# Both subtractions of a softplus on GpSimd, and a state-space front one state earlier

## The chip, the cores and the metric

One core of one Trainium2 chip runs the kernel. The metric is the device time of one execution in microseconds (us); the median of three runs of the kernel before is 1999.67 us (1996.06 to 2000.34).

## The reference

The input x holds 64 sequences of 64 tokens of width 128. Six layers follow each other, each on a layer norm of x and added back to it: cross attention with a feed-forward part, a state-space layer, a mixture of experts, cross attention, local and global attention, a second mixture of experts. The change is in the state-space layer:

```python
x_in, res = split(x @ in_proj_w + in_proj_b)        # 256 + 256 columns
xc = silu(conv_b + sum(shift(x_in, k) * conv_w[k] for k in range(4)))
d_raw, Bm, Cm = split(xc @ x_proj_w + x_proj_b)     # 16 columns each
delta = softplus(d_raw @ dt_proj_w + dt_proj_b)
A = -exp(A_log)                                     # 256 x 16
h[t] = exp(delta[t] * A) * h[t-1] + (delta[t] * xc[t]) * Bm[t]   # 16 states
y[t] = sum over the states of h[t] * Cm[t]
out = ((y + xc * D_skip) * silu(res)) @ out_proj_w + out_proj_b
```

The softplus is computed as max(z, ln(w) - ((w - 1) - e)), with z the argument, e = exp(min(z, 30)) and w = 1 + e rounded; (w - 1) - e, called the excess, is what the rounding of w added, and taking it off keeps small values exact. These are the two subtractions of the title: (w - 1) - e, and ln(w) less that.

## The kernel before

The program is written by hand, engine by engine: each engine has its own stream of instructions in a fixed order, and counters (semaphores) make one wait for another. Nothing is scheduled by a planner. The state-space stage (`mamba`) cuts the 4096 tokens into 8 chunks of 512 (8 sequences). The 256 inner channels lie on the partitions in two halves, the 512 tokens along the free axis. A chunk is one pass over the 16 states n. For each state:

- TensorE broadcasts row n of B (L1220) and of C (L1224) over the partitions, each into one PSUM bank.
- ScalarE computes the decay exp(delta * A) of the next state (L1303, two halves, four buffers) and copies the broadcast C to SBUF (`Cb`, L1321, two buffers).
- VectorE multiplies u = delta * xc with B (L1394, into PSUM) and runs the recurrence as a scan (L1401), two halves each; the scan writes `hs` (two buffers).
- GpSimd multiplies `hs` with C (L1460, `hC`, two buffers, "the product with C").
- TensorE adds `hC` into the sum over the states with an identity matrix (L1208), two states later.

What one chunk needs before its first state, its front, is computed during the chunk before it, spread over its states: after its work for state n each engine looks into a table of its own (`run_slots`) and runs the steps that stand there for n, with the flag False for the next chunk (front) and True for the chunk before (its end). The front's steps in order: norm of x on GpSimd (L1420, L1422, into `mxn`), transposes on TensorE (L1136, `turn`) and their copy on ScalarE (`evacuate`), projections, convolution taps and silu, the projections to B, C and d_raw, a split of B and C into three bf16 parts shared by ScalarE and GpSimd, and the softplus: `clip` (VectorE L1342), exponential and 1 + e (ScalarE L1285, L1287), `excess` (VectorE L1349), logarithm (ScalarE L1291), ln(w) less the excess (VectorE L1355) and the maximum with z (L1359, both in `deltas`), then u on GpSimd (L1447, `inputs`). The end's steps: `gate` on VectorE at slot 1 (L1366, waits for the last sum of the chunk before), `gated` on GpSimd, the output projection on TensorE and `finish` on VectorE (adds to x and takes its statistics, L1373 and L252). The front of chunk 0 stands ahead of the loop.

SyncE's queue and the DMA queues carry nothing of this stage. ScalarE loads a table when it goes from exponential to logarithm or silu and back (ACT_TABLE_LOAD in the trace). The tiles `sp_e`, `sp_w`, `sp_c` and `zc` hold e, w, the excess and ln(w); `sp_w` and `sp_c` serve the end's gate as well.

Of the kernel before, what the change touches and what calls it, by code (L numbers as in the profile page):

```python
# [63 lines left out]
def build(nc, src, out):  # L64
    with ExitStack() as ctx:
# [1030 lines left out]
        def mamba(feed):  # L1096
# [24 lines left out]
            def is_last(c):  # L1121
                return isinstance(c, int) and c == CHUNKS - 1
# [9 lines left out]
            def tensor(pe):  # L1132
# [58 lines left out]
                def sres_free(c, q):  # L1191
                    pe.wait_ge(Z["sres_ready"], c + 1)

                table = {2: [(False, turn)],
                         3: [(False, lambda c, q: project(c, q, (0, 1)))],
                         4: [(False, lambda c, q: project(c, q, (2, 3)))],
                         5: [(False, sres_free), (True, lambda c, q: project_out(c, q, (0, 1)))],
                         6: [(True, lambda c, q: project_out(c, q, (2, 3))), conv((1, 0))],
                         7: [conv((1, 1), (1, 2))], 8: [conv((1, 3), (0, 0))], 9: [conv((0, 1), (0, 2))],
                         10: [conv((0, 3))], 11: [(False, project_x)], 12: [(False, project_dt)]}  # L1200

                def add_up(c, n):

# [39 lines left out]
            def scalar(act):  # L1243
# [44 lines left out]

                def logarithm(c, q):
                    act.wait_ge(Z["w_ready"], c + 1)  # L1290
                    nc.scalar.activation(zc[:].rearrange("p m n -> p (m n)"), sp_w[:].rearrange("p m n -> p (m n)"),  # L1291
                                         ACT.Ln).then_inc(Z["ln_ready"], 1)

                front = ((2, evacuate), (3, x_in), (4, res), (10, x_conv), (11, d_raw), (12, split), (13, exponential),
                         (13, logarithm))
                table = {}
                for n, step in front:
# [36 lines left out]
            def vector(dve):  # L1334
# [8 lines left out]
                                                       ALU.min)  # L1343
                    last.then_inc(Z["zc_ready"], 1)

                def excess(c, q):
                    dve.wait_ge(Z["w_ready"], c + 1)
                    w, e, o = (x[:].rearrange("p m n -> p (m n)") for x in (sp_w, sp_e, sp_c))
                    nc.vector.scalar_tensor_tensor(o, w, -1.0, e, ALU.add, ALU.subtract).then_inc(Z["excess_ready"], 1)  # L1349

                def deltas(c, q):
                    dve.wait_ge(Z["ln_ready"], c + 1)
                    dve.wait_ge(Z["excess_ready"], c + 1)
                    for m in range(HALVES):
                        nc.vector.tensor_tensor(sp_w[:, m, :], zc[:, m, :], sp_c[:, m, :], ALU.subtract  # L1355
                                                ).then_inc(Z["less_ready"], 1)
                    for m in range(HALVES):
                        dve.wait_ge(Z["less_ready"], HALVES * c + m + 1)
                        last = nc.vector.scalar_tensor_tensor(delta[:, q, m, :], PS[:, B_DT[m], :], dtb[:, m:m + 1],  # L1359
                                                              sp_w[:, m, :], ALU.add, ALU.max)  # L1360
                    last.then_inc(Z["delta_ready"], 1)
# [14 lines left out]
                    for k in range(TPC):  # L1376
                        take_stats(X, TPC * c + k)

                front = ((12, clip), (13, excess), (14, deltas))
                table = {}  # L1380
                for n, step in front:
                    table.setdefault(n, []).append((False, step))
                table[LAG - 1] = [(True, gate)]
                table[6] = [(True, finish)]

                def chunk(c, q):
                    for n in range(DSTATE):
# [26 lines left out]
            def gpsimd(pool):  # L1414
                def norms(c, q):
                    x = X[:, bass.ds(TPC * c, TPC), :]
                    per_row = lambda v: v[:, bass.ds(c + 2, 1), 1, :].rearrange("p a k -> p (a k)").unsqueeze(
                        2).to_broadcast([P, TPC, D])
                    pool.wait_ge(s("F_moments"), c + 3)
                    nc.gpsimd.tensor_tensor(mxn[:], x, per_row(fmean), ALU.subtract)  # L1420
                    pool.drain()
                    nc.gpsimd.tensor_tensor(mxn[:], mxn[:], per_row(frstd), ALU.mult).then_inc(Z["xn_ready"], 1)  # L1422

                def gated(c, q):
                    pool.wait_ge(Z["yt_ready"], c + 1)
                    flat = lambda x: x.rearrange("p m n -> p (m n)")
                    nc.gpsimd.tensor_tensor(flat(yg[:]), flat(yt[:]), flat(sres[:, q, :, :]), ALU.mult
                                            ).then_inc(Z["yg_ready"], 1)

                def split1(c, q):  # L1430
                    pool.drain()
                    pool.wait_ge(Z["bcv_ready"], c + 1)
                    nc.gpsimd.tensor_tensor(bcr[:], bcv[0:BC3, :], bc16[:, q, :], ALU.subtract
                                            ).then_inc(Z["bcr_ready"], 1)
                    pool.drain()

                def split2(c, q):
                    pool.drain()
                    pool.wait_ge(Z["bct_ready"], c + 1)
                    nc.gpsimd.tensor_tensor(bc16[64:96, q, :], bcr[64:96, :], bct[64:96, :], ALU.subtract  # L1440
                                            ).then_inc(Z["bc3_ready"], 1)
                    pool.drain()

                def inputs(c, q):
                    pool.wait_ge(Z["delta_ready"], c + 1)
                    flat = lambda x: x[:, q, :, :].rearrange("p m n -> p (m n)")
                    nc.gpsimd.tensor_tensor(flat(u), flat(delta), flat(xc), ALU.mult).then_inc(Z["u_ready"], 1)  # L1447

                front = ((11, split1), (12, split2), (14, inputs))
                table = {n: [(False, step)] for n, step in front}  # L1450
                table[0] = [(False, norms)]
                table[LAG - 1] = [(True, gated)]

                def chunk(c, q):
                    for n in range(DSTATE):
                        pool.wait_ge(Z["cb_ready"], DSTATE * c + n + 1)
                        pool.wait_ge(Z["h_ready"], HALVES * DSTATE * c + HALVES * (n + 1))
                        if n >= NX or not is_first(c):
                            pool.wait_ge(Z["hC_used"], DSTATE * c + n - NX + 1)
                        nc.gpsimd.tensor_tensor(hC[:, n % NX, :, :], hs[:, n % NH, :, :],  # L1460
                                                Cb[:, n % 2, :].unsqueeze(1).to_broadcast([P, HALVES, CHUNK]),
                                                ALU.mult).then_inc(Z["hC_ready"], 1)
                        run_slots(table, n, c, q)

                nc.gpsimd.memset(xpad[:, :, :, 0:PAD], 0.0).then_inc(Z["pads_ready"], 1)
                norms(0, 0)
                feed["scale_shift"](pool, CHUNKS - 1)
                for _, step in front:
                    step(0, 0)
                chunks(pool, chunk)  # L1470
                gated(CHUNKS - 1, (CHUNKS - 1) % 2)

# [717 lines left out]
```

## Time and profile before

| | value |
|---|---|
| median of three runs | 1999.67 us (1996.06 to 2000.34) |
| the profiled execution | 1995.71 us, span 1993.4 us |
| busy, share of the span | TensorE 82%, VectorE 67%, ScalarE 49%, GpSimd 39% |
| state-space stage | about 440 to 990 us of the span |
| GpSimd, 128 products with C (L1460) | 303.8 us busy, 161.6 us idle ahead of them |
| VectorE, 256 scans (L1401) | 297.3 us busy |
| VectorE, first subtraction in the loop (L1349) | 7 times, 2.98 us each |
| VectorE, second subtraction in the loop (L1355) | 14 halves, 1.74 us each |
| ScalarE's decays (L1303) wait for delta | 7 times, 40.1 us in total |

The span runs from the first instruction to the last of the profiled execution; the launch around it is the rest of its time. A slice is a 40th of the span, 49.8 us. A timeline row gives the start, the duration of what it merges (xN instructions in a row), engine, line, operation, the tiles and their shapes, and in brackets how long the engine had been idle ahead of it and what ended the wait. Where consecutive instructions overlap, their durations add up to a little more than the time between their starts. The granted clock of TensorE is given as a share of 2.4 GHz.

### The profile page before, as it was taken

Reading aid. Unit: us, or ns where it says so; the run is one execution under the profiler, and the core shown is the slowest. Engines: PE = TensorE matmul, PEld = TensorE weight load, DVE = VectorE, ACT = ScalarE, POOL = GpSimd, SP = SyncE. Lnnn points to the kernel's source line nnn. Section 1 sums busy time; section 2 is a strip of 40 time slices with the busy share of each in tenths; the row PEclk is TensorE's granted clock in tenths of the full one; section 3 lists DMA queues with packets and bytes.
Section 4 is the critical chain, followed back from the end, with each engine's and each line's share of the span. In section 5 each row is a group of like instructions: output and inputs, shape, how many; then the busy total and the mean of one; then the engine's idle time right before and its main releaser. Section 6 shows DMA issues by size and latency. Waiting matters only on the chain.

```text
span 1993.4 us, 55966 instructions
## 1 busy us (share of the span) xinstructions
PE 1632.2 (82%) x20443; PEld 1089.7 (55%) x20475; DVE 1338.7 (67%) x2809; ACT 969.2 (49%) x2251; POOL 774.9 (39%) x541
## 2 busy tenths in 40 slices
PE   4999997748878977887647889399999799997685
PEld 3777775513333432333246789267666566665675
DVE  5666666858999999999873444555555456667423
ACT  2555556647576666756324556144343233332443
POOL 0111114536676766676556635011111023232543
PEclk9999998979888988988958999699999899996798
DMA  5000030000000000000012222300001200000224
GB/s 138 18 13 16 16 103 1 1 0 0 0 1 1 0 0 0 0 0 0 0 46 71 73 59 56 98 16 15 13 16 42 68 2 0 0 0 18 69 60 115
DMA packets 91575, 57.17 MB, mean 29 GB/s; under 512 B 15880, under 2 KB 85379, under 8 KB 91456
## 3 DMA queue, kind: packets, MB, share of 16 engines
q1 hardware_dynamic: 80128, 40.87, 7.9%
q0 software_dynamic: 7168, 12.71, 2.0%
q10 hardware_dynamic: 4160, 2.10, 0.4%
q8 instruction: 63, 1.03, 0.2%
q14 instruction: 56, 0.46, 0.1%
HBM read 38.71 MB, written 19.01 MB: 29 GB/s over the span
## 4 chain that ended last, share of the span: by engine, by line
PE 60%; issue 11%; DVE 10%; POOL 5%; ACT 4%; DMA 3%; POOLq 3%; SPq 3%; DVEq 2%; ACTq 0%
PE PS L492 7%; PE PS L1208 6%; PE PS L529 4%; PE PS L1638 4%; PE PS L497 3%; PE PS L1627 3%; PE PS L536 3%; PE PS L519 3%; PE PS L1154 2%; DVE hs L1401 2%; PE PS L450 2%; POOL rows_by_expert L1898 2%; PE PS L546 2%; PE PS L393 2%; PE PS L470 2%
## 5 line engine op out<-in xcount | busy, mean ns | idle before, releaser
L841 POOL TENSOR_TENSOR qexp<-qT,mask 128x512 f32<-128x512 f32 (+1 forms) x96 | 127.3, 1326 | 718.6 <-DVE qT L638 458.4
L1460 POOL TENSOR_TENSOR hC<-hs,Cb 128x1024 f32<-128x1024 f32 x128 | 303.8, 2375 | 161.6 <-DVE hs L1401 116.0
L1401 DVE TENSOR_TENSOR_SCAN hs<-dA,PS 128x512 f32<-128x512 f32 x256 | 297.3, 1202 | 0.0
L1208 PE MATMUL PS<-hC,ident 128*128 128x512 f32 x512 | 270.5, 655 | 11.6 <-POOL hC L1460 9.0
L650 DVE TENSOR_REDUCE negm<-PS 128x8 bf16<-128x1024 f32 (+1 forms) x160 | 194.9, 1218 | 56.8 <-PE PS L450 53.2
L1303 ACT ACTIVATE dA<-delta,Aneg 128x504 f32<-128x504 f32 x256 | 167.9, 705 | 41.9 <-DVE delta L1359 41.4
L801 ACT ACTIVATE pT<-PS 128x512 f32<-128x512 f32 x192 | 107.5, 595 | 164.4 <-PE PS L497 103.0
L1394 DVE TENSOR_TENSOR PS<-u,PS 128x512 f32<-128x512 f32 x256 | 163.4, 683 | 16.5 <-PE PS L1220 13.7
L1208 PEld LDWEIGHTS PS<-hC,ident 128*128 128x128 f32 x512 | 104.0, 208 | 124.2 <-issue 100.5
L1638 PE MATMUL PS<-E_W,hT 128*128 x1024 | 142.3, 283 | 14.0 <-issue 11.3
L492 PE MATMUL PS<-qexp,kT 32*128 32x256 f32 x1024 | 145.0, 400 | 3.8 <-ACT pT L798 1.6
L1627 PE MATMUL PS<-exT,wcur 128*128 128x128 f32 x1024 | 143.1, 286 | 4.3 <-DVE wcur L1851 2.5
L1690 ACT ACTIVATE hT<-PS,wcur 128x128 f32<-128x128 f32 x512 | 145.2, 373 | 1.2 <-PE PS L1627 1.0
L1638 PEld LDWEIGHTS PS<-E_W,hT 128*128 128x128 f32 x1024 | 127.4, 196 | 22.2 <-issue 22.1
L798 ACT ACTIVATE pT<-PS,kb 128x256 f32<-128x256 f32 x256 | 100.3, 474 | 71.9 <-PE PS L497 71.9
L1627 PEld LDWEIGHTS PS<-exT,wcur 128*128 128x128 f32 x1024 | 131.6, 201 | 6.5 <-ACT exT L1682 3.7
L1321 ACT ACTIVATE Cb<-PS 128x512 f32<-128x512 f32 x128 | 75.3, 588 | 115.3 <-PE PS L1224 84.6
L1898 POOL DMA_INDIRECT rows_by_expert<-XN,idx_g x96 | 93.4, 972 | 80.2 <-DVE idx_g L1781 51.6
L1682 ACT ACTIVATE exT<-PS 128x128 f32<-128x128 f32 x128 | 35.5, 277 | 171.6 <-PE PS L1619 171.6
L1863 DVE TENSOR_TENSOR ysb<-PS,b2b 128x128 f32<-128x128 f32 x128 | 37.4, 292 | 114.5 <-PE PS L1638 101.6
L643 DVE CAST qexp<-qexp 128x512 bf16<-128x512 f32 (+1 forms) x96 | 49.6, 516 | 91.9 <-POOL qexp L841 91.9
L1220 PE MATMUL PS<-bc,sel 96*128 96x512 bf16 x128 | 54.5, 425 | 67.7 <-DVE PS L1394 57.2
(281 smaller groups left out, 3389.9 us busy)
## 6 DMA issues: line engine op xcount, KB each, us to landing
xin<-rows_by_expert SPq DMA_DIRECT2D x128, 65.0 KB
ctxb<-in_ctx SPq DMA_DIRECT2D x64, 128.0 KB, 2.1
E_W<-in_ffn_W SPq DMA_DIRECT2D x32, 256.0 KB, 5.6
yb<-rows_by_token_U SPq DMA_DIRECT2D x16, 256.0 KB, 4.8
rows_by_expert<-zrows SPq DMA_DIRECT2D x32, 65.0 KB
X<-in_x ACTq DMA_DIRECT2D x4, 512.0 KB, 6.7
yb<-rows_by_token_V SPq DMA_DIRECT2D x8, 256.0 KB, 4.3
out<-X SPq DMA_DIRECT2D x8, 256.0 KB, 3.9
```

Source lines behind the costliest of these rows:

```text
L492: nc.tensor.matmul(PS[:, B_ST + i, b * 256:(b + 1) * 256], kT[rows, p, b * CTX:(b + 1) * CTX], qexp[rows, p, b * 256:(b + 1) * 256], start ...
L650: nc.vector.tensor_reduce(m, sc, AX_X, ALU.max, negate=True).then_inc(Z["negm_ready"], 1)
L841: nc.gpsimd.tensor_tensor(qexp[:, p, 0:QN].rearrange("p (b h q) -> p b h q", b=BPT, h=HG), qT[:, p, :].rearrange("p (b q) -> p b q", b=BPT ...
L1208: last = nc.tensor.matmul(PS[:, B_Y[m], :], ident[:], hC[:, n % NX, m, :], start=n == 0, stop=n == DSTATE - 1)
L1303: last = nc.scalar.activation(dA[:, g % NA, m, :, 1:], delta[:, q, m, :].rearrange("p (b q) -> p b q", q=SEQ)[:, :, 1:], ACT.Exp, scale=An ...
L1394: nc.vector.tensor_tensor(PS[:, B_X + m, :], u[:, q, m, :], PS[:, B_B, :], ALU.mult).then_inc(Z["bx_ready"], 1)
L1401: nc.vector.tensor_tensor_scan(hs[:, n % NH, m, :], dA[:, n % NA, m, :, :].rearrange("p b q -> p (b q)"), PS[:, B_X + m, :], 0.0, ALU.mult ...
L1460: nc.gpsimd.tensor_tensor(hC[:, n % NX, :, :], hs[:, n % NH, :, :], Cb[:, n % 2, :].unsqueeze(1).to_broadcast([P, HALVES, CHUNK]), ALU.mul ...
L1627: last = nc.tensor.matmul(PS[:, B_UP[q % NW], f * P:(f + 1) * P], wcur[:, q % NW, f * P:(f + 1) * P], exT[:, q % 2, :], start=True, stop=True)
L1638: last = nc.tensor.matmul(PS[:, B_DN[q % 2], 0:D], hT[:, q % NW, f, :], E_W2[:, bass.ds(e, 1), f, :].rearrange("p a d -> p (a d)"), start= ...
L1690: last = nc.scalar.activation(hT[:, q % NW, f, :], PS[:, B_UP[q % NW], f * P:(f + 1) * P], ACT.Relu if m == "U" else ACT.Gelu, bias=wcur[: ...
L1898: pool.indirect_dma_start(xs, bass.IndirectOffsetOnAxis(idx_g[:, g, c, k:k + 1], 0), XN[:, g, c, k, :], None).then_inc(Z[f"scat{g % 2}"], 16)
```

## The change

`excess` and the subtraction in `deltas` leave VectorE. ScalarE computes w - 1 with a copy and a bias, ahead of the logarithm; GpSimd takes e from it and then the result from ln(w), two operations of 128x1024 with a drain behind each, both at slot 13 behind the product with C of state 13, and the split, the steps ahead of the logarithm and the end's `finish` all stand one slot earlier in each engine's table. The logarithm, `deltas` and `inputs` stay at 13, 14 and 14; `gate` and `gated` stay at 1. The norm of the next chunk moves from behind the product with C of state 0 to ahead of it.

```diff
--- before.py
+++ after.py
@@ -1191,13 +1191,13 @@
                 def sres_free(c, q):
                     pe.wait_ge(Z["sres_ready"], c + 1)
 
-                table = {2: [(False, turn)],
-                         3: [(False, lambda c, q: project(c, q, (0, 1)))],
-                         4: [(False, lambda c, q: project(c, q, (2, 3)))],
-                         5: [(False, sres_free), (True, lambda c, q: project_out(c, q, (0, 1)))],
-                         6: [(True, lambda c, q: project_out(c, q, (2, 3))), conv((1, 0))],
-                         7: [conv((1, 1), (1, 2))], 8: [conv((1, 3), (0, 0))], 9: [conv((0, 1), (0, 2))],
-                         10: [conv((0, 3))], 11: [(False, project_x)], 12: [(False, project_dt)]}
+                table = {1: [(False, turn)],
+                         2: [(False, lambda c, q: project(c, q, (0, 1)))],
+                         3: [(False, lambda c, q: project(c, q, (2, 3)))],
+                         4: [(False, sres_free), (True, lambda c, q: project_out(c, q, (0, 1)))],
+                         5: [(True, lambda c, q: project_out(c, q, (2, 3))), conv((1, 0))],
+                         6: [conv((1, 1), (1, 2))], 7: [conv((1, 3), (0, 0))], 8: [conv((0, 1), (0, 2))],
+                         9: [conv((0, 3))], 10: [(False, project_x)], 11: [(False, project_dt)]}
 
                 def add_up(c, n):
 
@@ -1288,10 +1288,11 @@
 
                 def logarithm(c, q):
                     act.wait_ge(Z["w_ready"], c + 1)
-                    nc.scalar.activation(zc[:].rearrange("p m n -> p (m n)"), sp_w[:].rearrange("p m n -> p (m n)"),
-                                         ACT.Ln).then_inc(Z["ln_ready"], 1)
-
-                front = ((2, evacuate), (3, x_in), (4, res), (10, x_conv), (11, d_raw), (12, split), (13, exponential),
+                    zf, wf, cf = (x[:].rearrange("p m n -> p (m n)") for x in (zc, sp_w, sp_c))
+                    nc.scalar.activation(cf, wf, ACT.Copy, bias=-1.0).then_inc(Z["excess_ready"], 1)
+                    nc.scalar.activation(zf, wf, ACT.Ln).then_inc(Z["ln_ready"], 1)
+
+                front = ((1, evacuate), (2, x_in), (3, res), (9, x_conv), (10, d_raw), (11, split), (12, exponential),
                          (13, logarithm))
                 table = {}
                 for n, step in front:
@@ -1343,19 +1344,9 @@
                                                        ALU.min)
                     last.then_inc(Z["zc_ready"], 1)
 
-                def excess(c, q):
-                    dve.wait_ge(Z["w_ready"], c + 1)
-                    w, e, o = (x[:].rearrange("p m n -> p (m n)") for x in (sp_w, sp_e, sp_c))
-                    nc.vector.scalar_tensor_tensor(o, w, -1.0, e, ALU.add, ALU.subtract).then_inc(Z["excess_ready"], 1)
-
                 def deltas(c, q):
-                    dve.wait_ge(Z["ln_ready"], c + 1)
-                    dve.wait_ge(Z["excess_ready"], c + 1)
+                    dve.wait_ge(Z["less_ready"], c + 1)
                     for m in range(HALVES):
-                        nc.vector.tensor_tensor(sp_w[:, m, :], zc[:, m, :], sp_c[:, m, :], ALU.subtract
-                                                ).then_inc(Z["less_ready"], 1)
-                    for m in range(HALVES):
-                        dve.wait_ge(Z["less_ready"], HALVES * c + m + 1)
                         last = nc.vector.scalar_tensor_tensor(delta[:, q, m, :], PS[:, B_DT[m], :], dtb[:, m:m + 1],
                                                               sp_w[:, m, :], ALU.add, ALU.max)
                     last.then_inc(Z["delta_ready"], 1)
@@ -1376,12 +1367,12 @@
                     for k in range(TPC):
                         take_stats(X, TPC * c + k)
 
-                front = ((12, clip), (13, excess), (14, deltas))
+                front = ((11, clip), (14, deltas))
                 table = {}
                 for n, step in front:
                     table.setdefault(n, []).append((False, step))
                 table[LAG - 1] = [(True, gate)]
-                table[6] = [(True, finish)]
+                table[5] = [(True, finish)]
 
                 def chunk(c, q):
                     for n in range(DSTATE):
@@ -1441,17 +1432,33 @@
                                             ).then_inc(Z["bc3_ready"], 1)
                     pool.drain()
 
+                def excess(c, q):
+                    pool.wait_ge(Z["excess_ready"], c + 1)
+                    e, o = (x[:].rearrange("p m n -> p (m n)") for x in (sp_e, sp_c))
+                    nc.gpsimd.tensor_tensor(o, o, e, ALU.subtract)
+                    pool.drain()
+
+                def less(c, q):
+                    pool.drain()
+                    pool.wait_ge(Z["ln_ready"], c + 1)
+                    w, z, o = (x[:].rearrange("p m n -> p (m n)") for x in (sp_w, zc, sp_c))
+                    nc.gpsimd.tensor_tensor(w, z, o, ALU.subtract).then_inc(Z["less_ready"], 1)
+                    pool.drain()
+
                 def inputs(c, q):
                     pool.wait_ge(Z["delta_ready"], c + 1)
                     flat = lambda x: x[:, q, :, :].rearrange("p m n -> p (m n)")
                     nc.gpsimd.tensor_tensor(flat(u), flat(delta), flat(xc), ALU.mult).then_inc(Z["u_ready"], 1)
 
-                front = ((11, split1), (12, split2), (14, inputs))
-                table = {n: [(False, step)] for n, step in front}
-                table[0] = [(False, norms)]
+                front = ((10, split1), (11, split2), (13, excess), (13, less), (14, inputs))
+                table = {}
+                for n, step in front:
+                    table.setdefault(n, []).append((False, step))
                 table[LAG - 1] = [(True, gated)]
 
                 def chunk(c, q):
+                    if not is_last(c):
+                        norms(c + 1, 1 - q)
                     for n in range(DSTATE):
                         pool.wait_ge(Z["cb_ready"], DSTATE * c + n + 1)
                         pool.wait_ge(Z["h_ready"], HALVES * DSTATE * c + HALVES * (n + 1))
```

## Rows read from the trace of the kernel before

**Rows 1.** Page, VectorE's line of the 40 slices (busy tenths):

```profile
DVE  5666666858999999999873444555555456667423
```

**Rows 2.** Windows, two chunks: busy us of PE, PEld, DVE, ACT, POOL; PEclk, DMA, GB/s

```profile
648.04:716.73 68.69, 57.64 (x152) 24.75 (x151) 66.95 (x79) 46.29 (x69) 46.97 (x22) 0.90 0.00 0
...
785.42:855.79 70.37, 58.63 (x151) 24.74 (x150) 67.17 (x79) 46.29 (x69) 46.96 (x22) 0.89 0.00 0
```

**Rows 3.** Timeline of VectorE, states 12 to 1 (start us, us, engine, line, operation):

```profile
624.83 1.29 DVE L1394 TENSOR_TENSOR PS<-u,PS 128x512 f32<-128x512 f32 x2 [0.22 <-PE PS L1220]
...
629.58 1.28 DVE L1394 TENSOR_TENSOR PS<-u,PS 128x512 f32<-128x512 f32 x2
...
633.59 3.01 DVE L1349 SCALAR_TENSOR_TENSOR sp_c<-sp_w,sp_e 128x1024 f32<-128x1024 f32 x1 [0.49 <-ACT sp_w L1287]
636.52 1.28 DVE L1394 TENSOR_TENSOR PS<-u,PS 128x512 f32<-128x512 f32 x2
...
639.96 3.41 DVE L1355 TENSOR_TENSOR sp_w<-zc,sp_c 128x512 f32<-128x512 f32 x2
643.29 1.40 DVE L1359 SCALAR_TENSOR_TENSOR delta<-PS,dtb,sp_w 128x512 f32<-128x512 f32 x2
644.61 1.28 DVE L1394 TENSOR_TENSOR PS<-u,PS 128x512 f32<-128x512 f32 x2
...
648.04 1.26 DVE L1394 TENSOR_TENSOR PS<-u,PS 128x512 f32<-128x512 f32 x2
...
654.88 1.37 DVE L1366 SCALAR_TENSOR_TENSOR sp_w<-xc,Dskip,PS 128x512 f32<-128x512 f32 x2
```

**Rows 4.** Timeline of VectorE ahead of the first chunk:

```profile
431.73 1.22 DVE L1349 SCALAR_TENSOR_TENSOR sp_c<-sp_w,sp_e 128x1024 f32<-128x1024 f32 x1 [2.27 <-ACT sp_w L1287]
...
435.31 1.40 DVE L1359 SCALAR_TENSOR_TENSOR delta<-PS,dtb,sp_w 128x512 f32<-128x512 f32 x2
```

**Rows 5.** Timeline of GpSimd, the same chunk's end and the next one's begin:

```profile
633.17 2.34 POOL L1460 TENSOR_TENSOR hC<-hs,Cb 128x1024 f32<-128x1024 f32 x1 [0.50 <-DVE hs L1401]
640.11 2.71 POOL L1460 TENSOR_TENSOR hC<-hs,Cb 128x1024 f32<-128x1024 f32 x1 [4.60 <-DVE hs L1401]
644.76 2.36 POOL L1447 TENSOR_TENSOR u<-delta,xc 128x1024 f32<-128x1024 f32 x1 [1.95 <-DVE delta L1359]
...
655.26 1.04 POOL L1422 TENSOR_TENSOR mxn<-mxn,frstd 128x512 f32<-128x512 f32 x1 [0.21 <-issue]
```

**Rows 6.** Timeline of ScalarE, slots 12 to 14 of that chunk:

```profile
628.43 0.63 ACT L1279 ACTIVATE bc<-bcr 32x512 bf16<-32x512 f32 x1 [1.64 <-POOL bcr L1433]
...
632.50 1.06 ACT L1287 ACTIVATE sp_w<-sp_e 128x1024 f32<-128x1024 f32 x1
633.57 1.28 ACT L1291 ACT_TABLE_LOAD   x1
634.86 1.06 ACT L1291 ACTIVATE zc<-sp_w 128x1024 f32<-128x1024 f32 x1
...
637.23 1.32 ACT L1303 ACTIVATE dA<-delta,Aneg 128x504 f32<-128x504 f32 x2
638.46 0.57 ACT L1321 ACTIVATE Cb<-PS 128x512 f32<-128x512 f32 x1
```

**Rows 7.** Timeline of TensorE: transposes and sum in three chunks:

```profile
447.50 1.11 PE L1136 MATMUL PS<-ident,mxn 128*128 128x128 f32 x4 [2.45 <-POOL mxn L1422]
448.41 3.62 PE L1208 MATMUL PS<-hC,ident 128*128 128x512 f32 x4
...
656.35 0.66 PE L1136 MATMUL PS<-ident,mxn 128*128 128x128 f32 x4 [2.66 <-POOL mxn L1422]
656.85 1.88 PE L1208 MATMUL PS<-hC,ident 128*128 128x512 f32 x4
...
793.73 0.66 PE L1136 MATMUL PS<-ident,mxn 128*128 128x128 f32 x4 [2.96 <-POOL mxn L1422]
794.22 3.04 PE L1208 MATMUL PS<-hC,ident 128*128 128x512 f32 x4
```

## The prediction

> **What bounds the kernel now.** I read the slices of the page first: VectorE is at eight to nine tenths and more through the state-space stage (440 to 990 us of the span) and nowhere else for so long [rows 1], so an edit there is worth what it does to VectorE's queue. The windows come next: a chunk that also carries the next chunk's front takes 68.69 us, VectorE busy for 66.95 of it, GpSimd for 46.97; one of them took 70.37 [rows 2]. Seven of the eight chunks carry a front. Then VectorE's timeline around states 12 to 15. I call D(n) the start of VectorE's product of u with B for state n (L1394); two neighbours without anything between them are 3.43 us apart (644.61 to 648.04). The front breaks this pace: D(12) to D(13) 4.75, D(13) to D(14) 6.94, D(14) to D(15) 8.09 [rows 3]. In the last two gaps stand the two subtractions that go. The first (L1349) adds 6.94 - 3.43 = 3.51 us, 0.49 of it a wait for ScalarE; the second (L1355) holds VectorE from 639.96 to 643.29, 3.33 us. Together 6.84 us a chunk.
>
> **The change, part by part.** All times below are counted from D(13).
>
> Removed from VectorE: these 6.84 us. Both instructions are this long because GpSimd runs beside them: with GpSimd idle the first took 1.22 us [rows 4], in the loop 3.01, and the product with C that overlaps the second took 2.71 us in place of 2.34 to 2.36 [rows 3, 5]. No VectorE instruction that stays between D(13) and D(0) of the next chunk reads two SBUF tensors, so I count no such loss after.
>
> Added to GpSimd: two 128x1024 subtractions at slot 13, behind the product with C of state 13. No subtraction of this size is in the trace; the nearest rows are GpSimd's multiplication of u, the same shape, 2.36 us, and the contended 2.71 [rows 5]. I take 2.36. Nothing excludes a faster one, but no row is. Between two dependent GpSimd operations with a drain lie 0.21 us [rows 5].
>
> When does the second subtraction end? The product of state 13 starts at 633.17, 3.59 after D(13), and ends 5.93 after it [rows 3, 5]. Then 2.36 + 0.21 + 2.36 gives 10.86. Are ScalarE's inputs there? All steps up to the split move forward by one state, the exponential and the add of 1 too; the logarithm stays at 13. Before, the split starts 3.60 after D(12) (628.43 against 624.83) and the add of 1 ends at 633.56, 8.73 after D(12) [rows 3, 6]. After, this hangs on D(11), and D(13) is 4.75 (the clip, now behind state 11) + 3.43 = 8.18 behind D(11); so the add ends at 0.55. Behind it come a decay (1.32), a copy of C (0.57), the new copy with bias -1 (1.06, as the add of 1), the table load (1.28) and the logarithm (1.06): at most 5.29, so it ends by 5.84 [rows 6]. GpSimd wants it at 5.93 + 2.57 = 8.50: ScalarE has 2.7 us to spare, and its new copy of 1.06 costs nothing. If it did come late, what it is late beyond 2.7 would go on VectorE directly.
>
> So the delta step on VectorE, which could begin at 3.43 + 3.44 = 6.87 (D(14) and then the 3.44 from 636.52 to 639.96), waits until 10.86: 4.0 us of new idle time in place of 6.84 of work. Gain so far 2.84 us a chunk. Behind that waiting instruction stand D(15) and its scan on VectorE; TensorE's broadcast for state 15 and ScalarE's first decay of the next chunk wait too, as they did before.
>
> What is late next: the delta step takes 1.32 (643.29 to 644.61), so D(15) = 12.18 and D(0) could follow at 15.61. GpSimd, held up by the subtractions, does product 14 from 11.05 to 13.4, then u until 15.77; D(0) needs u, so 15.85: 0.24 lost. Product 15 then runs until 18.15, and the norm, now ahead of product 0, takes 2.29 more (two operations of 1.04 and 0.21 between): ready at 20.4 [rows 5]. The transposes on TensorE, now in slot 1, wait for it, and behind them in TensorE's queue is the sum for state 15, which the gate on VectorE needs. At full clock 0.5 + 1.88 from 20.4 [rows 7]: 22.8. The gate could begin at 15.85 + 2 x 3.42 = 22.69: 0.1 to 0.2 lost, with the wait's own latency. Bounds of this step: -0.1 (the norm early enough) to 2.4 (below). The GpSimd product 0 ends at 22.75, while the scan that needs its buffer starts about 24: free. That is what hides the norm's move; if it were 1.3 us later, that scan would wait.
>
> The shift of the other front steps: TensorE's, ScalarE's and VectorE's steps keep their order and their distances, each one state earlier, as do their waits; the finish with its statistics (from 6 to 5) costs VectorE the same. I put this at 0, between -0.5 and +0.5 a chunk: states 2 to 11 are near TensorE's own pace. No DMA is issued or moved in this stage.
>
> Per chunk: 6.84 - 4.0 - 0.24 - 0.15 = 2.45 us; seven fronts in the loop, 17.2. The eighth front stands ahead of the loop with nothing beside it. There, from the first subtraction at 431.73 to the delta step at 435.31 it is 3.58 us [rows 4]; after, copy 1.06 + 2.36 + 0.21 + 2.36 = 6.0: 2.4 lost. In chunk 0 the norm for chunk 1 now lies beside u, and the transposes no longer wait 2.45 us for it [rows 7]; that ends in a TensorE stretch at half speed either way. I take 1 of a possible 0 to 4. Sum: 17.2 - 2.4 + 1 = 15.8.
>
> TensorE's clock is the open term. Two idle stretches of TensorE stay in the after: about 3.9 us ahead of state 15's second broadcast (from D(14) + 1.3 and a broadcast, 5.1, to the copy of C behind the logarithm, a table load and a decay, 9.0), and about 2.7 ahead of the transposes (from two broadcasts behind D(0) + 1.3, 17.7, to 20.4). Before, a wait of 2.66 us ahead of the transposes was followed by a sum of 1.88 us, one of 2.96 by a sum of 3.04 [rows 7], the time of a sum partly at 1.2 GHz in place of 2.4; that chunk is the one of 70.37, 1.68 longer [rows 2], and one more of the chunks 1 to 6 shows the same. After, such a drop delays the sum that the gate waits for, by 3.04 - 1.88 = 1.2, and about 0.3 follows: 1.5 a chunk. I expect it in four of these six: 4 x 1.5 less the two drops that are in the time already, 2 x 1.68, is 2.6. Gain 15.8 - 2.6 = 13.2.
>
> The Trainium skill (GPSIMD Engine Reference, "When to use GPSIMD") gives elementwise work to VectorE and calls GpSimd about twice as slow on two inputs. The rows agree for an engine alone, 1.22 against 2.36. At that lone price for both, VectorE would get back only 0.49 + 2 x 1.22 = 2.9 a chunk for 4.4 of new waits, and the kernel would lose 1.5 x 7 + 2.4 = 13 us; what is removed here, though, holds VectorE for 3.01 and 3.33 [rows 3].
>
> **Rivals.** (a) Clock, mild: the drop in all six chunks, at 1.5 up to 2.9 (1.2 at the gate and the 1.68 of before in full), and nothing won in chunk 0: 17.2 - 2.4 + 3.4 - 9 = 9 down to 17.2 - 2.4 + 3.4 - 17.4 = 1. For it: the wait ahead of the transposes lies close to those that were followed by a drop. Against: four of the six escaped. Time 1991 to 1999.
> (b) Clock, hard, the slower side: TensorE still at 1.2 GHz when the norm is ready. Then transposes (1.11) and sum (3.62) end at 25.1 [rows 7] and the gate starts 2.4 late, and state 3's broadcast, behind a projection at half speed, costs another 1.7: 4.1 a chunk. It decides from (17.2 - 2.4 + 3.4) / 4.1 = 4.4, that is from five of the six chunks on; in all six the kernel is 6 us slower, 2006. For it: chunk 0 shows just these durations. Against: after the long idle stretch TensorE is at work nearly without break for some ten us before the transposes, and before, the six transposes of the later chunks all ran at 2.4 GHz.
> (c) The subtractions cost 2.71 each, as the contended product: 0.7 more idle time a chunk, 13.2 - 4.9: a gain of 8, 1991.
> (d) No drop at all and the stall in chunk 0 gone: 17.2 - 2.4 + 4 + 3.4 = 22: 1977.
>
> **Numbers.** The profiled execution took 1995.71 us (span 1993.4); the median of the three runs is 1999.67, with 1996 as the lowest and 2000 as the highest. The gain of 13 goes on the median: 1987. Forecast (gain 9 to 18) 0.42; (c) 0.09; (d) 0.06; (a) 0.22, half of it under 4 us; (b) or another loss 0.21, of which 0.05 stays within 4 us. About 0.2%, 4 us, is what a measurement of this kernel can tell. Faster 0.42 + 0.09 + 0.06 + 0.11 = 0.68, same 0.16, slower 0.16. The range reaches from (d) to no gain: 1977 to 2000.
>
> **What would show it.** Right: no L1349 or L1355 on VectorE, the delta step waiting about 4 us for GpSimd in seven chunks, chunks near 66.3 us, GpSimd some 4.7 us busier a chunk, two subtractions of 2.36 back to back. Wrong: the delta step waiting for ScalarE; a wait of VectorE's gate for TensorE of more than 1 us in most chunks; the granted clock at 1.2 GHz under the transposes; GpSimd subtractions over 2.7 us.

## The result, and the profile after

The kernel after takes 1989.44 us in the median of six runs (1985.21 to 1993.06), the kernel before in the same job 2000.01 (1996.06 to 2002.37): a ratio of 0.9948, 95% interval 0.9931 to 0.9965. It is faster by 10.6 us; 13 were forecast. The profiled execution of after took 1990.37 us, its span 1988.5.

The page of the kernel after: engines, VectorE's slices and the queue that carries instructions (packets, MB, share), to be held against [rows 1]. VectorE has 46.5 us less work, GpSimd 35.9 more, and the slices of the state-space stage are no longer full:

```profile
PE 1633.8 (82%) x20443; PEld 1091.6 (55%) x20475; DVE 1292.2 (65%) x2785; ACT 975.9 (49%) x2259; POOL 810.8 (41%) x557
...
DVE  5666665849888988999773434655555456667423
...
q14 instruction: 67, 0.55, 0.1%
```

Windows of two chunks of after, from delta step to delta step (columns as in [rows 2]). VectorE is busy for 61 us where it was 67, yet a chunk is only 0.1 to 0.4 us shorter than the 68.69 of before: the work that left it became idle time.

```profile
502.15:570.70 68.55, 57.88 (x150) 24.76 (x150) 60.97 (x75) 47.11 (x69) 51.29 (x24) 0.92 0.00 1
639.11:707.49 68.38, 57.75 (x151) 24.99 (x150) 60.85 (x75) 47.12 (x69) 51.34 (x24) 0.92 0.00 0
```

Timeline of VectorE in after, state 14 to the gate of the next chunk (the counterpart of [rows 3]): three idle times, for GpSimd's subtraction, for u, and at the gate for TensorE's sum.

```profile
494.69 1.27 DVE L1385 TENSOR_TENSOR PS<-u,PS 128x512 f32<-128x512 f32 x2
495.87 2.32 DVE L1392 TENSOR_TENSOR_SCAN hs<-dA,PS 128x512 f32<-128x512 f32 x2
502.15 1.41 DVE L1350 SCALAR_TENSOR_TENSOR delta<-PS,dtb,sp_w 128x512 f32<-128x512 f32 x2 [3.96 <-POOL sp_w L1445]
503.48 1.28 DVE L1385 TENSOR_TENSOR PS<-u,PS 128x512 f32<-128x512 f32 x2
...
507.17 1.29 DVE L1385 TENSOR_TENSOR PS<-u,PS 128x512 f32<-128x512 f32 x2 [0.18 <-POOL u L1451]
...
516.35 1.41 DVE L1357 SCALAR_TENSOR_TENSOR sp_w<-xc,Dskip,PS 128x512 f32<-128x512 f32 x2 [2.24 <-PE PS L1208]
```

Timeline of GpSimd in after over the same stretch ([rows 5] of before): the two subtractions back to back, and the norm that ends at 511.73.

```profile
497.23 2.34 POOL L1438 TENSOR_TENSOR sp_c<-sp_c,sp_e 128x1024 f32<-128x1024 f32 x1
499.77 2.34 POOL L1445 TENSOR_TENSOR sp_w<-zc,sp_c 128x1024 f32<-128x1024 f32 x1 [0.21 <-issue]
502.36 2.36 POOL L1467 TENSOR_TENSOR hC<-hs,Cb 128x1024 f32<-128x1024 f32 x1 [0.24 <-issue]
504.67 2.37 POOL L1451 TENSOR_TENSOR u<-delta,xc 128x1024 f32<-128x1024 f32 x1
...
510.69 1.04 POOL L1413 TENSOR_TENSOR mxn<-mxn,frstd 128x512 f32<-128x512 f32 x1 [0.22 <-issue]
```

Timeline of TensorE in after, the transposes and the sum behind them. These are the durations of the half-speed row in [rows 7], and the granted clock is 0.50 in both stretches, where it was 1.00 in those of 656.35 and 656.85; before, no later chunk's transposes took more than 0.66.

```profile
511.79 1.11 PE L1136 MATMUL PS<-ident,mxn 128*128 128x128 f32 x4 [2.66 <-POOL mxn L1413]
512.69 3.62 PE L1208 MATMUL PS<-hC,ident 128*128 128x512 f32 x4
```

In chunks 3 and 5 the gate does not wait. Something else stands there, which no step of the prediction has. VectorE's timeline in after, state 14 to the gate, chunk 3 (`issue`: nothing that the profile shows was waited for):

```profile
639.11 1.41 DVE L1350 SCALAR_TENSOR_TENSOR delta<-PS,dtb,sp_w 128x512 f32<-128x512 f32 x2 [3.92 <-POOL sp_w L1445]
...
645.00 0.69 DVE L1385 TENSOR_TENSOR PS<-u,PS 128x512 f32<-128x512 f32 x1 [1.04 <-POOL u L1451]
647.29 0.70 DVE L1385 TENSOR_TENSOR PS<-u,PS 128x512 f32<-128x512 f32 x1 [1.60 <-issue]
...
653.55 1.38 DVE L1357 SCALAR_TENSOR_TENSOR sp_w<-xc,Dskip,PS 128x512 f32<-128x512 f32 x2
```

The loop over chunks runs over pairs (1, 2), (3, 4), (5, 6): chunks 3 and 5 begin at a turn of the loop. In the stretch 639 to 657 the instruction queue moved three packets of 8 KB.

This table has, for each kernel run, the time from each delta step to the next (us, from VectorE's timeline; column c is about chunk c). The ratio of each kernel is to before as timed beside it.

| kernel | 0 | 1 | 2 | 3 | 4 | 5 | 6 | ratio to before [95%] |
|---|---|---|---|---|---|---|---|---|
| before | 68.90 | 70.38 | 68.70 | 68.69 | 68.69 | 70.37 | 68.69 | 1 |
| after | 63.28 | 68.55 | 68.41 | 68.38 | 68.28 | 68.27 | 68.27 | 0.9948 [0.9931, 0.9965] |
| subtractions only | 66.05 | 67.83 | 68.01 | 71.17 | 68.00 | 71.58 | 68.75 | 0.9983 [0.9968, 0.9998] |
| norm only | 65.79 | 69.94 | 68.25 | 68.25 | 68.25 | 68.25 | 68.26 | 0.9968 [0.9951, 0.9986] |
| front and norm only | 64.24 | 66.28 | 67.92 | 66.23 | 67.85 | 67.92 | 67.92 | 0.9909 [0.9895, 0.9923] |
| after, sum first | 63.41 | 65.33 | 65.50 | 67.63 | 65.50 | 67.86 | 65.50 | 0.9905 [0.9884, 0.9925] |
| after, TensorE kept busy | 62.56 | 66.84 | 68.02 | 68.66 | 65.81 | 68.73 | 66.93 | 0.9932 [0.9914, 0.9949] |
| sum first, loop written out | 63.74 | 65.23 | 65.24 | 65.23 | 65.23 | 65.22 | 65.25 | 0.9854 [0.9835, 0.9874] |
| sum first, eight drains | 62.29 | 65.33 | 65.51 | 65.44 | 65.50 | 65.46 | 65.50 | 0.9870 [0.9846, 0.9893] |
| after, eight drains | 63.39 | 68.61 | 68.44 | 68.34 | 68.31 | 68.28 | 68.27 | 0.9936 [0.9911, 0.9961] |
| front only, sum first | 63.38 | 65.62 | 65.57 | 65.57 | 65.56 | 65.56 | 65.56 | 0.9850 [0.9826, 0.9874] |
| second subtraction on GpSimd, sum first | 60.92 | 63.67 | 63.84 | 67.49 | 63.84 | 66.82 | 63.85 | 0.9833 [0.9814, 0.9853] |
| the same, eight drains | 60.59 | 63.67 | 63.85 | 63.78 | 63.83 | 63.77 | 63.85 | 0.9801 [0.9772, 0.9829] |

### The profile page after: what moved, and what is told of

Its sections match the earlier page's. It is cut to its first block, busy times and chain, and to the rows that moved or that the text cites. A ratio compares the mean times of both kernels' runs of the same rounds, so it can differ in the third digit from the quotient of the medians.

```text
span 1988.5 us, 55970 instructions
## 1 busy us (share of the span) xinstructions
PE 1633.8 (82%) x20443; PEld 1091.6 (55%) x20475; DVE 1292.2 (65%) x2785; ACT 975.9 (49%) x2259; POOL 810.8 (41%) x557
## 4 chain that ended last, share of the span: by engine, by line
PE 61%; issue 10%; DVE 8%; POOL 6%; POOLq 5%; DMA 3%; ACT 3%; SPq 2%; DVEq 2%; ACTq 0%
PE PS L492 7%; PE PS L1208 6%; PE PS L1645 4%; PE PS L529 4%; PE PS L1634 4%; PE PS L497 4%; PE PS L536 3%; PE PS L519 3%; PE PS L1154 2%; PE PS L450 2%; PE PS L546 2%; POOL rows_by_expert L1905 2%; POOL hC L1467 2%; PE PS L393 2%; PE PS L470 2%
## 5 line engine op out<-in xcount | busy, mean ns | idle before, releaser
L1208 PE MATMUL PS<-hC,ident 128*128 128x512 f32 x512 | 265.8, 645 | 10.8 <-POOL hC L1467 7.9
L1915 POOL DMA_INDIRECT rows_by_token_U<-ysb,xin x80 | 80.0, 1000 | 75.2 <-DVE ysb L1874 70.2
```

The costliest lines, as they stand in the source:

```text
L1208: last = nc.tensor.matmul(PS[:, B_Y[m], :], ident[:], hC[:, n % NX, m, :], start=n == 0, stop=n == DSTATE - 1)
```

## The experiments

### Which part of the change pays

The kernel after, its steps put back into their old slots and the norm back behind the product with C; both subtractions stay on GpSimd:

```diff
-front = ((11, clip), (14, deltas))                  # VectorE, the other engines alike
+front = ((12, clip), (14, deltas))
```

> Only the subtractions go to GpSimd; every front step and the norm stand where they stood before. Theory 1 (the gate's new wait of 2.0 us comes from TensorE's queue: the sum of state 15 stands behind the transposes, which wait for the norm): here the sum of state 15 has no transposes ahead of it, so the gate does not wait; the delta step waits 4 us as in the changed kernel, ScalarE's logarithm ending about 1 us ahead of the second subtraction; a chunk takes 68.69 - 2.6 = 66.1 us, the whole kernel about 16 us less than before, near 1984. Theory 2 (the cost is the clock at 1.2 GHz, wherever the transposes stand): states 2 and 3 of each chunk lose the 1.7 us that two chunks of the kernel before lost, and the kernel ends near 1990, as the changed one.

The kernel before, its front one state earlier and its norm ahead; both subtractions stay on VectorE:

```diff
-front = ((12, clip), (13, excess), (14, deltas))    # VectorE, the other engines alike
+front = ((11, clip), (13, excess), (14, deltas))
```

> Only the front moves one state earlier and the norm ahead of the product of state 0; both subtractions stay on VectorE. Theory 1: the gate waits about 2 us in every chunk, the wait of 0.5 us ahead of the first subtraction goes, chunk 0 loses its stall of about 3 us; sum 6 x 1.5 - 3 - 3.4 (the two drops of before): 0 to 6 us slower than before, 2000 to 2006. Theory 2: the clock is back ahead of the transposes as in the kernel before, since the idle stretches are those of before; no wait at the gate over 0.3 us, 5 to 7 us faster than before, 1994.

The kernel before, with the norm alone moved:

```diff
-table[0] = [(False, norms)]
+if not is_last(c):
+    norms(c + 1, 1 - q)         # ahead of the 16 products with C
```

> The kernel before with one edit: the norm of the next chunk ahead of the product with C of state 0. Both subtractions on VectorE, every slot as before. Theory 1 (the gain of the earlier front comes from the exponential being done one state earlier): the norm alone brings what chunk 0 loses to its late front (2 to 4 us) and the two chunks of 70.37 (3.4 us), and leaves 68.7 in the others: 1992. Theory 2 (the gain comes from the transposes no longer waiting for the norm): most of the 18 us of the front's edit are here, periods near 66.3 to 67: 1982.

Measured: the subtractions alone 1995.43 us beside 1997.18, the front with its norm 1980.15 beside 1997.18, the norm alone 1994.43 beside 2000.66. The part that the change is named after brings a sixth of a per cent; the part that looks like tidying brings 17 us by itself, more than the whole change. Both forecasts for each of the two missed it. The norm is 6 of these 17, near the 1992 of its theory 1: the table shows 3 in chunk 0, 2 in chunk 5 and 0.4 in each other one. The rest, some 11, comes when the front is also one state earlier; the earlier front without the norm was not run. Timelines of VectorE, then of GpSimd, in the kernel with the front alone, states 13 and 14:

```profile
627.83 1.19 DVE L1349 SCALAR_TENSOR_TENSOR sp_c<-sp_w,sp_e 128x1024 f32<-128x1024 f32 x1
...
632.39 3.41 DVE L1355 TENSOR_TENSOR sp_w<-zc,sp_c 128x512 f32<-128x512 f32 x2
...
627.99 3.25 POOL L1461 TENSOR_TENSOR hC<-hs,Cb 128x1024 f32<-128x1024 f32 x1 [1.06 <-DVE hs L1401]
632.54 2.71 POOL L1461 TENSOR_TENSOR hC<-hs,Cb 128x1024 f32<-128x1024 f32 x1 [1.31 <-DVE hs L1401]
```

The first subtraction takes 1.19 us, not 3.01. Before, it waited 0.49 us for ScalarE, GpSimd's product of state 13 had started 0.42 us ahead of it, and it ended 1.09 us behind that product's end (633.17 + 2.34 = 635.51; 633.59 + 3.01 = 636.60) [rows 3, 5]. With ScalarE one state ahead there is no wait, the subtraction starts 0.16 us ahead of the product, and it is the product that takes 3.25 in place of 2.36, which delays nobody here. D(13) to D(14) falls from 6.94 to 4.54. The second subtraction, half by half, shows the same: its first half (128x512) starts 0.15 us ahead of the product of state 14 and takes 0.66, its second half starts behind it and takes 2.83. The Trainium skill (SBUF — State Buffer, "Who interferes with whom") says that a VectorE instruction with two SBUF inputs contends with a GpSimd instruction that reads SBUF, that the ports they share are an exclusive lock, and that issue order decides which of the two blocks. These rows agree, on both sides. The prediction called the subtraction long "because GpSimd runs beside" it, and did not ask which of the two starts first.

Not every chunk keeps these 2.4 us. Chunks 1 and 3 take 66.28 and 66.23, 2 less than elsewhere with the norm alone (68.25); in chunks 2, 4, 5 and 6, at 67.85 to 67.92, the gate waits 1.61 to 2.02 for a sum of 3.09 to 3.44 us, 1.88 at 2.4 GHz. So theory 1 had the gate's wait right in four chunks, though both subtractions are on VectorE here.

With the subtractions alone the delta step waits 3.92 to 3.98, as in after, chunk 0 gets the forecast gain (68.90 to 66.05), and the other chunks do not. VectorE's, then TensorE's timeline of that kernel, chunk 1:

```profile
520.19 1.29 DVE L1385 TENSOR_TENSOR PS<-u,PS 128x512 f32<-128x512 f32 x2 [0.99 <-PE PS L1220]
...
515.87 1.01 PE L1136 MATMUL PS<-ident,mxn 128*128 128x128 f32 x4 [2.97 <-POOL mxn L1413]
516.67 3.27 PE L1208 MATMUL PS<-hC,ident 128*128 128x512 f32 x4
```

Transposes and sum run mostly at 1.2 GHz (0.66 and 1.88 at 2.4), and the broadcast behind them makes state 3 wait 0.99 and the next ones 0.34 to 0.38 each: about 2 us, as in after, at another place. Chunks 3 and 5 lose 3.2 and 3.6 more at the loop's turn.

### Is it the clock that makes the gate wait?

The sum of state 15 goes ahead of the transposes in TensorE's queue (`run_slots` runs the transposes):

```diff
-run_slots(table, n, c, q)
+if n != 1:
+    run_slots(table, n, c, q)
 if n >= LAG:
     add_up(c, n - LAG)
 elif not is_first(c):
     add_up(c - 1, DSTATE + n - LAG)
+if n == 1:
+    run_slots(table, n, c, q)
```

> The changed kernel, with the sum of state 15 ahead of the transposes in TensorE's slot 1. Theory 1: the gate waits for nothing, because product 15 ends 4.5 us before the gate can begin and a sum at half speed takes 3.6; chunks 1, 2, 4 and 6 take 2.0 us less, 8 us in all, 1981; in chunks 3 and 5 the wait in the middle of state 0's first product (1.5 us, put down to issue) stays. Theory 2: the transposes and projections at half speed cost states 2 and 3 what the gate no longer waits: no more than 3 us less than the changed kernel.

TensorE gets products by zero weights in its idle stretches; they add nothing to the sum over the states:

```diff
+if n == DSTATE - 1 and not is_last(c):
+    keep_busy(4)                # 128x512 products by zero, into the sum's bank
...
 add_up(c - 1, DSTATE + n - LAG)
+if n == 0:
+    keep_busy(3)
```

> The changed kernel, with extra TensorE products by a zero weight in its idle stretches: four of 128x512 at state 15 ahead of the broadcast of C, three behind the sum at state 0; they add zero to the running sum. Theory 1: if the clock stays at 2.4 GHz, transposes take 0.66 and the sum 1.88, and the gate waits 0.2 us in place of 2.0: 8 us less than the changed kernel, 1981. Theory 2 says the same of this run. If the gate still waits 2 us with the clock at 2.4 GHz, it is the norm that is late, and neither holds.

Measured: 1976.66 with the sum first, lower than expected, and 1982.67 with TensorE kept busy. Timelines of TensorE and of VectorE's gate with the sum first, chunk 1:

```profile
509.49 1.98 PE L1208 MATMUL PS<-hC,ident 128*128 128x512 f32 x4 [0.40 <-POOL hC L1470]
511.75 0.66 PE L1136 MATMUL PS<-ident,mxn 128*128 128x128 f32 x4 [0.27 <-POOL mxn L1416]
...
514.00 1.38 DVE L1360 SCALAR_TENSOR_TENSOR sp_w<-xc,Dskip,PS 128x512 f32<-128x512 f32 x2
```

The sum no longer waits for the norm, and TensorE is not idle for 2.66 us ahead of the transposes: they run at 2.4 GHz, the gate finds its sum done, and chunks without a turn of the loop fall by 2.8 to 3.2 us, the gate's 2.0 to 2.2 and smaller waits behind it. In the other kernel the order is that of after, and TensorE runs at 2.4 GHz. Timelines of TensorE and of the gate in chunk 4, the one chunk from 1 to 6 in which nothing else holds VectorE up on its way to the gate:

```profile
715.30 0.66 PE L1137 MATMUL PS<-ident,mxn 128*128 128x128 f32 x4 [1.11 <-POOL mxn L1424]
715.79 1.88 PE L1209 MATMUL PS<-hC,ident 128*128 128x512 f32 x4
...
717.74 1.38 DVE L1368 SCALAR_TENSOR_TENSOR sp_w<-xc,Dskip,PS 128x512 f32<-128x512 f32 x2
```

The norm is still what the transposes wait for, and the gate does not wait; no gate in chunks 1 to 6 does. So the half-speed rows did make the gate wait. That it comes to 0.9932 and not to 0.9905 is the price of the filling: in three chunks state 1 waits 1.05, 2.39 and 1.28 us for its broadcast, which now stands behind it, and two chunks lose 3.5 us at the loop's turn.

### What happens at the loop's turn

The kernel with the sum first, its loop over chunks written out on every engine; and the same kernel with the loop, but with eight drains on VectorE ahead of it, at a place where VectorE waits anyway:

```diff
-chunk(0, 0)
-with eng.Fori(0, (CHUNKS - 2) // 2) as i:
-    for q in (1, 0):
-        chunk(2 * i + 2 - q, q)
-chunk(CHUNKS - 1, (CHUNKS - 1) % 2)
+for c in range(CHUNKS):
+    chunk(c, c % 2)
```

> The kernel with the sum of state 15 ahead of the transposes (e3_sum_first), with the loop over the chunks written out, so that no engine branches back. Theory 3 (the 2.2 us that chunks 3 and 5 still lose at state 0 are VectorE waiting for its own instructions behind the loop's branch): no wait put down to issue in the middle of state 0's first product; all chunks 65.4 to 65.5 us; about 4.5 us less than e3_sum_first, 1972. Rival (the second half waits for something of GpSimd's, u being late): the two chunks stay at 67.7.

```diff
-for _, step in front:
+for n, step in front:
+    if step is deltas:
+        for _ in range(8):
+            dve.drain()
     step(0, 0)
 chunks(dve, chunk)
```

> e3_sum_first with eight drains more in VectorE's program ahead of the loop, where it idles for 8 us: only the place of the loop's instructions in memory moves, by eight. Theory 3 in its narrow form (VectorE's loop straddles one block of instructions more than before, because the code ahead of it got shorter): the instruction fetches inside the loop's later turns go and chunks 3 and 5 take 65.5 us, 1972. If the fetches stay, the place is not the cause: 1976.7 as e3_sum_first.

Measured: 1970.19 and 1971.15; in both, chunks 1 to 6 are even, at 65.2 to 65.5. VectorE's timeline at the start of chunk 3, with the sum first, and then with the drains:

```profile
638.86 0.70 DVE L1388 TENSOR_TENSOR PS<-u,PS 128x512 f32<-128x512 f32 x1 [1.07 <-POOL u L1454]
640.88 0.69 DVE L1388 TENSOR_TENSOR PS<-u,PS 128x512 f32<-128x512 f32 x1 [1.32 <-issue]
...
633.97 1.29 DVE L1388 TENSOR_TENSOR PS<-u,PS 128x512 f32<-128x512 f32 x2 [0.29 <-POOL u L1457]
```

Eight instructions that do no work remove the loss, and the instruction queue moves 57 packets in place of 67. What decides is where VectorE's loop lies in its stream of instructions: in before it lies well (56 packets), and so it does in each kernel here with both subtractions on VectorE; after executes 24 instructions fewer on VectorE, six of them ahead of the loop, and its loop lies elsewhere. The Trainium skill (Runtime: NRT & Kernel Launch, "Instruction fetch mechanics") says that an engine holds two blocks of its instructions, and that a branch back to one that is no longer held fetches it again. The packets at the turns agree; how large the blocks are, no run here shows. Theory 3 held in its narrow form: the place of VectorE's loop alone.

The drains on the kernel after itself, its order on TensorE left as it is:

> The kernel after, with the eight drains alone; its order on TensorE is left as it is. Theory 1: the wait for instructions in chunks 3 and 5 (2.2 us) and the gate's wait for the half-speed transposes (2.0 us) stand in one place and hide each other; without the first, the second shows in all six chunks: all periods 68.3, the time 1988 to 1990, as after. Theory 2: they are separate losses; without the fetch chunks 3 and 5 fall to about 66.3, the time to 1985.

Measured: 1988.87, and chunks 1 to 6 at 68.27 to 68.61: theory 1. The fetch is gone (57 packets), and the gate now waits in chunks 3 and 5 too. VectorE's timeline, chunk 3:

```profile
644.22 1.29 DVE L1385 TENSOR_TENSOR PS<-u,PS 128x512 f32<-128x512 f32 x2 [0.29 <-POOL u L1454]
...
653.27 1.41 DVE L1357 SCALAR_TENSOR_TENSOR sp_w<-xc,Dskip,PS 128x512 f32<-128x512 f32 x2 [2.10 <-PE PS L1208]
```

The two losses hid each other: in after, mending one alone would have been read as "no effect".

### What the subtractions are worth once the order is mended

The kernel with the front alone, and the sum first: both subtractions on VectorE, to be held against "sum first, eight drains", which has both on GpSimd.

> Front one state earlier, norm ahead, the sum of state 15 ahead of the transposes, and both subtractions on VectorE. Theory 1: the gate's waits of 1.6 to 2.0 us in four chunks of e2_front_only go, every chunk takes 66.2 us, 7 us less than e2_front_only: 1973. So both subtractions on GpSimd are worth 0.8 us a chunk (65.5 against 66.2), not the 2.5 of the prediction. Theory 2: no gain over e2_front_only.

The same, with only the second subtraction on GpSimd:

```diff
-front = ((10, split1), (11, split2), (14, inputs))
+front = ((10, split1), (11, split2), (13, less), (14, inputs))    # GpSimd; first one stays on VectorE
```

> e7_front_sum_first with the second subtraction alone on GpSimd: the first one stays on VectorE, where it took 1.19 us in e2_front_only and added 1.1 to the gap from D(13) to D(14). Product 13, 3.25 us there, ends 6.8 after D(13), the subtraction at 9.4, so the delta step waits 1.5 us in place of 4.0, and D(15) comes 1.8 us earlier than with both on VectorE: chunks of 64.4 us, 12 us less than e7_front_sum_first, 1961. If the loop's instructions are fetched again at each turn, as in the kernels with both subtractions on GpSimd, 4 us of that are lost.

And that with the eight drains:

> The kernel with the second subtraction alone on GpSimd and the sum first, plus eight drains on VectorE ahead of the first deltas. Theory 1: the two long chunks of that kernel (67.49 and 66.82 us beside 63.84) are long only because VectorE's loop instructions lie where each loop turn fetches them again; moved by the eight instructions, both fall to 63.8, 6.6 us less than the 1965.84 measured without: 1959. Theory 2: something of the new order at the loop's turn costs this; then the drains change nothing: 1966.

Measured: 1968.71 (both on VectorE, period 65.57), 1971.15 (both on GpSimd, 65.50), 1965.84 (one on each) and, with the drains, 1957.46 (63.8 in every chunk from 2 on, as theory 1 had it). The first was forecast at 1973 and 66.2 a chunk, the third at 64.4 a chunk and, with the fetch, near 1965. Moving both is worth nothing: VectorE wins 1.11 + 3.35 us of work a chunk and pays a wait of 3.9 and some 0.3 for u. Moving one is worth 1.7 us a chunk, as VectorE's, then GpSimd's timeline of the last kernel shows:

```profile
617.63 1.20 DVE L1352 SCALAR_TENSOR_TENSOR sp_c<-sp_w,sp_e 128x1024 f32<-128x1024 f32 x1
...
623.38 1.41 DVE L1357 SCALAR_TENSOR_TENSOR delta<-PS,dtb,sp_w 128x512 f32<-128x512 f32 x2 [1.11 <-POOL sp_w L1449]
...
617.79 3.24 POOL L1469 TENSOR_TENSOR hC<-hs,Cb 128x1024 f32<-128x1024 f32 x1 [1.06 <-DVE hs L1399]
621.00 2.34 POOL L1449 TENSOR_TENSOR sp_w<-zc,sp_c 128x1024 f32<-128x1024 f32 x1
```

The first subtraction costs VectorE 1.1 us, ahead of the product; the second, 3.35 us there, becomes a wait of 1.11. The other choice, the first subtraction alone on GpSimd, was not run. This kernel is the fastest of all, 2% below before.

## Why the prediction was right in its sum, and where its steps failed

**Right.** The delta step waits for GpSimd 3.91 to 3.96 us in seven chunks (forecast 4.0); the subtractions take 2.34 with 0.21 between them (2.36 and 0.21); ScalarE is in time: in chunk 1 its logarithm (L1293) ends at 495.80 + 1.06 = 496.86, 2.9 us ahead of the subtraction that needs it (2.7); D(0) waits 0.18 to 0.37 for u where nothing else interferes (0.24). In the prologue the delta step starts 3.56 us later, of which 1.07 came from ahead of the changed code: 2.5 (2.4). The norm is ready 20.45 us after D(13) (20.4).

**Failed: the gate's wait.** The step put 0.15 a chunk on it, and 1.5 where the clock drops, in four of six. It is 2.03 to 2.24 in the four chunks where it shows, and in the run with the drains it stands in all six. So chunks take 68.3 us, not 66.3, and two of the prediction's own signs of being wrong are there: a gate's wait of over 1 us in most chunks, and 1.2 GHz under the transposes. What failed is the sentence that TensorE "is at work nearly without break" before the transposes, so that they would start at full clock: they took 1.06 to 1.12 in every later chunk. It is rival (b)'s place and nearly its 2.4, but its second half did not come: behind the gate, VectorE waits for no broadcast over 0.44 us. The six waits of the drains' run add up to 12.6 where the sum had 6.0 of clock and some 0.9 of latency.

**Failed: chunk 0.** It was to bring 1 us beyond the common gain. Its period fell by 5.6; without the gate's 0.15 the common part is 2.6, so 3.0. VectorE's waits of 2.88, 0.90 and 0.34 us for TensorE's broadcasts fell to 1.14 and 0.34, since the norm and the transposes are earlier; the norm alone brings 3.1 there. The prediction named 0 to 4 and took a low value with no row for it.

**Failed: what the shift is worth.** It stood at 0, between -0.5 and +0.5. In the sum of the whole change that did no harm, because the 3.51 us of the first subtraction, of which an earlier exponential by itself takes 2.40, were counted as removed anyway. But a reader would conclude that the subtractions' move is the change and the shift its servant, and the runs show more nearly the opposite: 17 us for the front with its norm, not 2 for the subtractions alone.

**Not foreseen: the loop's turn.** Some 2.2 us in chunks 3 and 5. In after it cost nothing, as it took the place of the gate's wait; with the sum first it cost 4.5 us (67.63 and 67.86 beside 65.50).

The account of the two profiled executions: chunk 0 5.6, the two long chunks of before 1.8 and 2.1, the other four 1.4 together, less 2.5 in the prologue and 0.4 in the last chunk, is 8 us (13.2 forecast); 1.1 ahead of the stage and 2.1 behind it, where nothing was changed, went the other way. The medians differ by 10.6, with an interval of 7 to 14. Against the forecast, chunks 1 to 6 bring 6.7 us less (5.4 where it had 12.1), most of it at the gate, and chunk 0 brings 2 more. That the number came out so near is in part luck: the loss at the gate and the gain in chunk 0 were both put too low, the unforeseen loss at the loop's turn fell where the gate would have waited, and the medians lie further apart than the two profiled executions.

## What to carry to other kernels

Where two instructions on two engines lengthen each other, look at which one starts first before moving either: letting the one on the bound engine start ahead was worth more here than taking it off that engine. Work moved to a slower engine comes back as a wait, and is worth the difference; move as much as just fills the other engine's slack, which here was the second of the two subtractions. Put what an urgent consumer needs (the sum) ahead of what waits for a late producer (the transposes) in an in-order queue, and look at the clock under every idle stretch that a change makes longer.

## What the runs showed of the hardware that was not expected

The length of one engine's instruction stream ahead of a loop can cost 2.1 to 3.6 us at each turn, and the timeline names only `issue` and, for a part of it, a wait for `u`; the packets of the instruction queue (67 against 57) give it away.

The length of TensorE's last wait does not decide at which speed it goes on: transposes behind a wait of 2.42 to 2.97 us took 0.66 in before, behind 2.45 to 2.66 they took 1.11 or 1.12 in after. Nor does one more idle stretch ahead of it. After has one of 3.6 us ahead of state 15's second broadcast, which stands with the sum first as well; there the last wait is 0.27, and the transposes take 0.66. But with the front alone, chunk 4's transposes took 1.11 behind 2.34 us, with no wait over 2.1 in the 25 us ahead, and with the subtractions alone chunks 1, 2 and 4 took 1.01, 0.75 and 0.66 behind 2.96 or 2.97, with a stretch of 5.5 some 13 us ahead of it. What decides is open.
